# Wrapped rows stored ahead of the last four gathers, and near rows handled in two halves, for the first four units of a DLRM tower

**Trace summary.** The page is one execution under the profiler, slowest core; times in us unless marked ns, Lnnn a source line. Parts: engine busy times, 40 slices in busy tenths (PEclk is TensorE's granted clock), DMA queues, the critical chain, the costliest instruction groups (busy, mean ns, idle before and its releaser), DMA issues.

```text
span 763.3 us, 8009 instructions
## 1 busy us (share of the span) xinstructions
PE 727.0 (95%) x2574; PEld 463.2 (61%) x2574; DVE 688.6 (90%) x515; ACT 408.6 (54%) x570; POOL 580.8 (76%) x452
## 2 busy tenths in 40 slices
PE   0798799999999999999999999999999999999998
PEld 0334465566666766666666666666766666667766
DVE  2228799999999999999999999999999999999994
ACT  1015455555655656556555565655555665555673
POOL 6777688788878887888878877888878888734463
PEclk9999899999999999999999999999999999999999
DMA  4588898889777777888778877878878779777410
GB/s 126 125 190 203 204 230 209 191 195 217 199 163 191 192 186 182 194 216 201 168 173 197 194 188 186 216 198 175 186 177 192 188 190 216 191 175 181 102 32 0
DMA packets 101838, 136.21 MB, mean 178 GB/s; under 512 B 73147, under 2 KB 79726, under 8 KB 89732
## 3 DMA queue, kind: packets, MB, share of 16 engines
q1 hardware_dynamic: 91252, 131.75, 70.7%
q0 software_dynamic: 10240, 2.64, 3.4%
q10 hardware_dynamic: 304, 1.31, 0.7%
HBM read 127.46 MB, written 8.20 MB: 178 GB/s over the span
## 4 chain that ended last, share of the span: by engine, by line
PE 88%; POOL 5%; DMA 3%; issue 2%; DVE 1%; SPq 0%; ACT 0%; POOLq 0%
PE cur L585 15%; PE cur L586 15%; PE cur L576 14%; PE cur L551 14%; PE cur L554 10%; PE cur L592 8%; PE cur L561 7%; POOL emb L188 5%; DMA near<-x_dram 3%; PE mlp_ps L614 2%; PE mlp_ps L622 2%; DVE z L473 1%; DMA emb<-table,ids_sb 1%; PE mlp_ps L629 0%; DMA base_sb<-id_base 0%
## 5 line engine op out<-in xcount | busy, mean ns | idle before, releaser
L188 POOL DMA_INDIRECT emb<-table,ids_sb x320 | 305.1, 953 | 84.2 <-issue 66.9
L197 POOL TENSOR_TENSOR z_plo<-zr,z_hi 128x1024 fp32r<-128x1024 f32 (+2 forms) x128 | 275.5, 2153 | 86.7 <-ACT z_hi L331 50.4
L326 ACT ACTIVATE z_hi<-zs 128x1024 fp32r<-128x1024 f32 (+2 forms) x128 | 143.6, 1122 | 248.4 <-DVE zs L487 248.4
L585 PE MATMUL cur<-z_hi,w_hi 128*128 128x512 f32 x512 | 253.9, 496 | 0.0
L492 DVE TENSOR_TENSOR zr<-feat_rep,factor 128x1536 f32<-128x1536 f32 (+2 forms) x128 | 208.1, 1626 | 0.0
L586 PE MATMUL cur<-z_hi,w_lo 128*128 128x512 f32 x512 | 202.5, 396 | 0.0
L500 DVE TENSOR_TENSOR z_lo<-zs,z_hi 128x1024 fp32r<-128x1024 f32 (+2 forms) x128 | 170.0, 1328 | 8.3 <-PE cur L592 7.4
L487 DVE TENSOR_TENSOR zs<-feat_rep,factor 128x1024 f32<-128x1024 f32 (+2 forms) x128 | 171.0, 1336 | 4.9 <-ACT factor L351 1.1
L331 ACT ACTIVATE z_hi<-zr 128x1024 fp32r<-128x1024 f32 (+2 forms) x128 | 123.0, 961 | 25.4 <-DVE zr L492 21.1
L576 PE MATMUL cur<-zr,w_sb 128*128 128x512 f32 x256 | 131.1, 593 | 1.7 <-DVE zr L492 1.7
L551 PE MATMUL cur<-z,w_sb 117*128 117x512 f32 x256 | 120.6, 615 | 6.7 <-DVE z L473 6.7
(11 more groups left out here) (51 smaller groups left out, 356.6 us busy)
## 6 DMA issues: line engine op xcount, KB each, us to landing
feat_rep<-x_dram SPq DMA_DIRECT2D x32, 1280.0 KB, 8.4
hid_rep<-h_dram SPq DMA_DIRECT2D x31, 1024.0 KB
near<-x_dram SPq DMA_DIRECT2D x32, 936.0 KB
own<-x_dram SPq DMA_DIRECT2D x32, 234.0 KB
hop<-x_dram SPq DMA_DIRECT2D x32, 234.0 KB
emb<-table,ids_sb POOLq DMA_INDIRECT x320
h_dram<-act SPq DMA_DIRECT2D x30, 128.0 KB
x_dram<-emb SPq DMA_DIRECT2D x32, 80.0 KB, 3.7
```

The costliest lines, as they stand in the source:

```text
L188: nc.gpsimd.indirect_dma_start(emb[q][:, g, :], None, table, bass.IndirectOffsetOnAxis(ids_sb[:, k:k + 1], 0)).then_inc(gathered[q], 16)
L197: nc.gpsimd.tensor_tensor(z_plo[n % PLO_BUFS][:, 0:m, :], zr[n % ZR_BUFS][:, 0:m, :], z_hi[n % HI_BUFS][:, d:d + m, :].bitcast(f32), ALU.s ...
L326: nc.scalar.activation(z_hi[n % HI_BUFS][:, 0:DVE_LO[u][t], :], zs[:, 0:DVE_LO[u][t], :], ACT.Copy).then_inc(hi_made, 1)
L585: nc.tensor.matmul(layer1_bank(u)[:], w1_hi[:, t, s, :], z_hi[n % HI_BUFS][:, s, :], start=t == 0 and both == SI and s == 0, stop=False)
```

**Old kernel.**

| what | before |
|---|---|
| time, median of 3 (lowest, highest) | 765.91 us (764.7 to 766.17) |
| the profiled execution's own time | 765.14 us |
| its span | 763.3 us |
| busy: PE, VectorE, GpSimd, ScalarE | 95%, 90%, 76%, 54% |
| granted TensorE clock over the span | 0.993 |
| granted clock, 84 to 88, 88 to 92, 92 to 96 us | 0.84, 0.50, 0.81 |
| granted clock, 130 to 134, 134 to 138, 138 to 142 us | 1.00, 0.57, 1.00 |
| PE busy, 157 to 735 us | 578.00 of 578.00 us |
| DMA busy share, 22 to 60 us and 60 to 85 us | 0.68 and 0.91 |

**Reference program.**

```python
e = jnp.stack([tbl_0[ids[:, 0]], ..., tbl_38[ids[:, 38]]], axis=1)   # (1024, 39, 16)
z0 = jnp.einsum('bid,bjd->bdij', x0, x0).reshape(B, D, F0 * F0)      # x0 = e
cur0 = jax.nn.relu(jnp.einsum('bdk,kl->bld', z0, W0))                # W0 (39*39, 128)
next_h, direct0 = jnp.split(cur0, 2, axis=1)
z1 = jnp.einsum('bid,bjd->bdij', x0, next_h).reshape(B, D, F0 * Fk)
cur1 = jax.nn.relu(jnp.einsum('bdk,kl->bld', z1, W1))                # W1 (39*64, 128)
z = jnp.sum(jnp.concatenate([direct0, cur1], axis=1), axis=-1)
h = jnp.concatenate([z.reshape(B, -1), dense_ctx], axis=1)
h = jnp.maximum(h @ W_top1 + b_top1, 0.0)
h = jnp.maximum(h @ W_top2 + b_top2, 0.0)
y = h @ W_top3
```

**Change tried.** For units 0 to 3 the first six gathers of a unit signal a semaphore of their own, and the three stores of wrapped rows go out as soon as these six have landed, ahead of the store of all rows (later units keep the store of all rows first). Also for units 0 to 3, the `near` load is two loads of two rows each, the near product is two products, and PE waits for each half before its two matmuls. The semaphore counts that other engines wait for follow from two functions.

```diff
+HEAD, HEAD_UNITS = 6, 4
+HALVED = 4
...
+        def near_parts(u):
+            return 2 if u < HALVED else 1
+
+        def near_made(u, h=-1):
+            return sum(near_parts(v) + 1 for v in range(u)) + (near_parts(u) if h < 0 else h + 1)
+
+        def far_made(u):
+            return near_made(u) + 1
...
-                    bass.IndirectOffsetOnAxis(ids_sb[:, k:k + 1], 0)).then_inc(gathered[q], 16)
+                    bass.IndirectOffsetOnAxis(ids_sb[:, k:k + 1], 0)).then_inc(
+                        head_gathered[u] if u < HEAD_UNITS and g < HEAD else gathered[q], 16)
...
-            def store_x(u):
+            def store_wraps(u):
                 q = u % EB
-                sp.wait_ge(gathered[q], 16 * FG * (u // EB + 1))
-                sp.dma_start(bass.AP(x_dram.tensor, u * X_UNIT, [[DIM, P], [FB * U, FG], [1, DIM]]),
-                             emb[q][:, :, :]).then_inc(x_stored[q], 16)
                 for row, g0, g1, p0, p1 in WRAPS:
                     sp.dma_start(bass.AP(x_dram.tensor, u * X_UNIT + row * U, [[DIM, p1 - p0], [FB * U, g1 - g0], [1, DIM]]),
                                  emb[q][p0:p1, g0:g1, :]).then_inc(x_stored[q], 16)
+
+            def store_x(u):
+                q = u % EB
+                if u < HEAD_UNITS:
+                    sp.wait_ge(head_gathered[u], 16 * HEAD)
+                    store_wraps(u)
+                sp.wait_ge(gathered[q], 16 * FG * (u // EB + 1) - (16 * HEAD if q < HEAD_UNITS else 0))
+                sp.dma_start(bass.AP(x_dram.tensor, u * X_UNIT, [[DIM, P], [FB * U, FG], [1, DIM]]),
+                             emb[q][:, :, :]).then_inc(x_stored[q], 16)
+                if u >= HEAD_UNITS:
+                    store_wraps(u)
...
-                    sp.wait_ge(z0_made, 2 * u)
-                sp.dma_start(near[:], bass.AP(x_dram.tensor, u * X_UNIT, [
-                    [U, FIELDS], [NEAR * U, CYC], [1, NEAR * U]])).then_inc(near_in, 16)
+                    sp.wait_ge(z0_made, far_made(u - 1))
+                if u < HALVED:
+                    for h in range(2):
+                        sp.dma_start(near[:, 2 * h:2 * h + 2, :], bass.AP(x_dram.tensor, u * X_UNIT + 2 * h * U, [
+                            [U, FIELDS], [NEAR * U, CYC], [1, 2 * U]])).then_inc(near_half_in[h], 16)
+                else:
+                    sp.dma_start(near[:], bass.AP(x_dram.tensor, u * X_UNIT, [
+                        [U, FIELDS], [NEAR * U, CYC], [1, NEAR * U]])).then_inc(near_in, 16)
...
-                nc.vector.tensor_tensor(z0[:, 0:NEAR, :], near[:],
-                                        factor[k % 2][0:PAIR0, :].unsqueeze(1).broadcast_to([PAIR0, NEAR, U]), ALU.mult).then_inc(z0_made, 1)
+                if u < HALVED:
+                    for h in range(2):
+                        dve.wait_ge(near_half_in[h], 16 * (u + 1))
+                        nc.vector.tensor_tensor(z0[:, 2 * h:2 * h + 2, :], near[:, 2 * h:2 * h + 2, :],
+                                                factor[k % 2][0:PAIR0, :].unsqueeze(1).broadcast_to([PAIR0, 2, U]), ALU.mult).then_inc(z0_made, 1)
+                else:
+                    dve.wait_ge(near_in, 16 * (u + 1 - HALVED))
+                    nc.vector.tensor_tensor(z0[:, 0:NEAR, :], near[:],
+                                            factor[k % 2][0:PAIR0, :].unsqueeze(1).broadcast_to([PAIR0, NEAR, U]), ALU.mult).then_inc(z0_made, 1)
...
-                pe.wait_ge(z0_made, 2 * u + 1)
                 for t in range(NEAR):
+                    if u < HALVED and t % 2 == 0:
+                        pe.wait_ge(z0_made, near_made(u, t // 2))
+                    elif t == 0:
+                        pe.wait_ge(z0_made, near_made(u))
                     nc.tensor.matmul(cur0[:], w0_sb[:, t, :], z0[:, t, :], start=t == 0, stop=False)
-                pe.wait_ge(z0_made, 2 * u + 2)
+                pe.wait_ge(z0_made, far_made(u))
```

More of the change, by code:

```diff
@@ L139, in tower @@
         gathered = [sem(f"gathered{q}") for q in range(EB)]
+        head_gathered = [sem(f"head_gathered{u}") for u in range(HEAD_UNITS)]
         x_stored = [sem(f"x_stored{q}") for q in range(EB)]
         near_in = sem("near_in")
+        near_half_in = [sem(f"near_half_in{h}") for h in range(2)]
         own_in = sem("own_in")
@@ L275, in _ @@
             store_x(1)
-            sp.wait_ge(near_in, 16)
+            for h in range(2):
+                sp.wait_ge(near_half_in[h], 16)
             sp.wait_ge(hop_in, 16)
@@ L343, in move_factor @@
                     if before == "own":
-                        act.wait_ge(z0_made, 2 * v + 1)
+                        act.wait_ge(z0_made, near_made(v))
                     elif before == "hop":
-                        act.wait_ge(z0_made, 2 * v + 2)
+                        act.wait_ge(z0_made, far_made(v))
                     else:
@@ L466, in make_z0_near @@
                 k = FACTOR_AT["own", u, 0]
-                dve.wait_ge(near_in, 16 * (u + 1))
                 dve.wait_ge(factor_moved, k + 1)
```

**Predicted.** PE is saturated from 157 to 735 us, so only the start before it can move. Stores 1.7 plus halves 1.1 give 2.8 us, with about 0.2 for the clock: 762.9 us expected, range 760.3 to 765.4.

**Outcome.** The edit hardly moved the run time (-0.26%).

| what | before | after |
|---|---|---|
| time, median of 21 each, same chip | 766.05 us (763.81 to 768.17) | 764.27 us (761.74 to 767.92) |
| ratio after to before, 95% interval | | 0.9974 (0.9964 to 0.9985) |
| the profiled execution's own time, its span | 765.14, 763.3 us | 763.61, 761.8 us |
| granted TensorE clock over the span | 0.993 | 0.998 |
| PE busy, VectorE busy | 727.0, 688.6 us | 726.2, 689.2 us |

The change takes 2.0 us off (0.0026 x 766.05; 1.1 to 2.8 us by the interval), and 1.5 us in the two profiled executions.

What follows compares the result with a forecast made beforehand.

Steps and rivals of the forecast that it cites:

- the place: Start of PE's saturated part: after unit 3's last gather, wrapped stores from 58.60 us hold unit 2's load until 60.37.
- the sum: Whole kernel: 1.7 us from the wrapped stores plus 1.1 from the halves, 2.8, and about 0.2 for the clock.
- The halves let VectorE make 1.1 us of unit 3's near product while the second half travels.: VectorE at unit 3: 1.1 of the 2.29 us near product done early, so with the stores through some 2.7 us earlier.
- The wrapped stores leave the place between unit 3's store of all rows and the loads of unit 2, and the transfers behind move up by 1.7 us.: SyncE's queue before unit 2's loads: the wrapped stores' 1.8 us goes, and transfers queued behind move up about 1.7 us.
- Only unit 3 counts.: Start of the kernel: the 1.7 and 1.1 us were both counted at unit 3, with no gain for units 0 to 2.
- PE's earlier start is worth little by itself; the idle time comes back between near and far.: PE at unit 3: start near 83.5 us, but most idle time and the low clock return before the far product.
- GpSimd's shift counts, and a shorter wait may spare the drop of the clock that followed.: PE's 1.77 us wait at 133.91 us: GpSimd's 2.7 us shift counts and may spare part of the drop to 0.57.

**Why the prediction was right, and where its account was not.**

The forecast was 762.9 us, 3.0 us less than the 765.91 us of the first three executions, with a range of 760.3 to 765.4. Measured were 764.27 us, 2.0 us less by the ratio 0.9974 (0.9964 to 0.9985). The direction and the place held, and the time lies in the range; the sum was 1 us too large, and one part of the mechanism was left out. That the time lies in the range is in part luck: VectorE was forecast to be through with unit 3's near product 2.7 us earlier, and in the trace it was 1.4; the range reached down to a gain of 0.5 us.

The main cause: the change lets VectorE enter layer 1 of unit 1 earlier, and that moment sets the end. From there PE and VectorE are so full that nothing is caught up (PE was busy for 577.8 of the 578 us from 157 to 735). In ten profiled kernels this moment lay between 83.54 and 97.01 us, and the span was always 674.7 to 677.1 us longer. The change moved it from 87.65 to 86.26 us, and the span from 763.3 to 761.8. These two figures are one trace each, and 1.4 us is less than the 2.4 us by which the rest differs between kernels; that the gain is real is shown by the 21 executions of each, and how it divides rests on the traces.

- *The halves let VectorE make 1.1 us of unit 3's near product while the second half travels.* Right: half a product took 1.22 us instead of 2.29, so in the two traces 1.07 of the 1.39 us come from here. With the halves alone the kernel took 0.9989 of before (0.997 to 1.0008), which fits and does not prove it by itself.
- *The wrapped stores leave the place between unit 3's store of all rows and the loads of unit 2, and the transfers behind move up by 1.7 us.* The place is a gate: six more stores there, 3.4 us of issue, cost 3.2 us (1.0042, 1.0027 to 1.0057), though part of that can be the transfers of those stores themselves. But in the traces the term was too large. The loads of unit 2 left 3.28 us earlier, unit 3's near load only 0.77 us earlier (70.72 against 71.49 us), since it waits for unit 2's far product, and that for rows which landed at 68.28 us; unit 3's last near rows landed 0.3 us earlier. With 0.79 MB less queued ahead of them, VectorE went on 2.72 us earlier than with the whole change, although the rows were asked for 1.0 us later: the DMA engines' backlog had become the limit. With the moved stores alone the kernel took 0.998 (0.9958 to 1.0001), so how much of the 1.7 us arrives is known no closer than 0 to 3.2 us.
- *Only unit 3 counts.* This was implied by a sum that had no term for units 0 to 2, and it is the step that failed. With both parts at unit 3 alone the kernel took 0.9996 (0.9981 to 1.0011), which shows no gain and just overlaps the 0.9974 (0.9964 to 0.9985) of the whole change. The hint stood in the trace of before: VectorE had idled only 1.00 us ahead of unit 2's near product, and its factor, which ScalarE moves, was ready only 0.56 us before the product began (66.95 against 67.51 us). So earlier loads of unit 2 could bring that product forward by about 0.5 us; after that it waits for ScalarE behind layer 1 of unit 0, which hangs on unit 1's rows. With both parts at unit 3 alone, and also with the wrapped stores alone, this second chain was the longest, with layer 1 of unit 0 at 61.27 and 62.99 us. The changes at units 0 to 2 move that chain: in the four traces that have both parts there layer 1 of unit 0 began at 54.4 to 56.1 us, in the six others at 58.0 to 63.0. They also bring unit 3's last gather in earlier, at 56.6 instead of 58.2 us, as the transfer of unit 0's hidden rows, which holds it up, is over sooner; with half of those bytes in the kernel before the gather took 2.23 us instead of 4.04. With both parts at units 0 to 2 only, the kernel took 0.999 (0.9973 to 1.0006). Neither group of units alone shows the gain of both; the intervals are too wide to say by how much they need each other.
- *PE's earlier start is worth little by itself; the idle time comes back between near and far.* Right: PE began 2.95 us earlier and then idled 1.68 us before the far part. When PE was made to wait for both halves, the kernel took 0.9952 (0.993 to 0.9975), no more than with the whole change.
- *GpSimd's shift counts, and a shorter wait may spare the drop of the clock that followed.* GpSimd began unit 1's subtractions 1.40 us earlier (90.56 instead of 91.96) and not 2.7. PE's wait for it near 133 us fell from 1.77 to 1.21 us, and the granted clock stayed at 1.00, so that eight matmuls took 3.60 instead of 5.29 us. No part of the 1.7 us thus spared is seen at the end. The next wait, 0.56 us at 136.84 us, was for VectorE, and the three traces with the drop at this place (behind waits of 1.77, 1.81 and 1.84 us) had 675.7, 675.7 and 677.1 us from VectorE's entry to the end, the seven without it (waits of 1.19 to 1.84 us) 674.7 to 676.7. The page "TensorE: Matmul & The Clock Gate" of the Trainium skill, section "HAM oscillation — how this bites in real kernels", describes this pattern, a matmul group that starts cold because PE waited for data ahead of it. The trace of before agrees at unit 3: behind 3.87 us of idle time the granted clock was 0.50 (1.2 GHz) from 88 to 92 us, and the eight matmuls took 6.49 us. The trace after agrees only in part: behind 2.39 us the group began at a granted clock of 1.00, fell to 0.50 (1.2 GHz) some 0.6 us later, and took 5.37 us. The length of the wait alone does not set the cost, as behind 3.92 us, with PE waiting for both halves, the same eight also took 5.37.

That the hidden rows' transfer slows the gather fits what the page "DMA: Bandwidth & Descriptors" of the Trainium skill says under "Queues, rings and completion order": each DMA engine goes round the queues that have work, a packet from one and then the next. The trace agrees so far as it can: the two are on different queues, and the gather's rows were 1.8 us quicker with half the other's bytes. It can't show the order of the packets.

What stays open: how the 2.0 us divide between the two parts, and so which term of the sum made it 1 us too large; why, from the issue of unit 2's loads to the end of the wait for unit 3's rows, the transfers took 28.0 us (57.09 to 85.1) after and 25.1 us (60.37 to 85.44) before. Most other kernels here needed 26 to 30 us, so the trace of before may be a quick one and not the rule; then the moved stores are worth more than the 0.3 us that the two traces show.

**What to carry to other kernels.**

Before a shift is counted in full, look at the wait that it shortens: the idle time printed in front of the instruction that it releases (here 1.00 us) is the most that it can give there. It gives less where another input of that instruction comes late too (here a factor, which left about 0.5 us). From then on a second chain rules, and it must be moved as well. When a product waits for a load and the engine idles ahead of it, splitting both in two can give back half the product's time (1.1 us in the traces here; the times of the halves alone, 0.9989 with 0.997 to 1.0008, neither prove it nor show a cost). An earlier start of the busiest engine brought nothing here, where its next input hung on VectorE, which that start did not move.

**What the runs showed that had not been expected.**

- The start of this kernel varies by itself: the kernel before took 762.59 to 771.05 us in 28 executions on one chip, and layer 1 of unit 0 began at 57.99 us in its trace and at 59.72 in that of a kernel with the same code up to there. A difference of 1 us between two traces says little; the regular part is the rest, 674.7 to 677.1 us in all ten.
- A gather of 64-byte rows took 4.04 us from issue to landing beside a load of 1.05 MB on another queue, and 2.23 us beside 0.52 MB.
- Stores added at a place and stores taken out of it were not worth the same: 3.4 us of them more cost 3.2 us of the kernel's time, while with the loads behind 3.3 us earlier unit 3's rows landed 0.3 us earlier (the second from two traces, the first from all executions).
